# The first block taken tile by tile, the weights of the second unit loaded earlier, a key tile left unturned, and low parts reordered at three renewals and in the last chunk

## The diff under test

- First block: the low-rank rows are split, turned, multiplied and added tile by tile, as each of the four gathers lands, instead of after all four; the zeroing of their buffer goes from GpSimd to VectorE, four decay tables go before it on ScalarE and twelve behind it, and the first scaling on ScalarE and the first transposes come ahead of the second block's copy and product.
- VectorE copies the raw blocks and makes the value weights' low parts in another order, and adds one tile of the second block ahead of the first block's low parts.
- The weights of unit 1 are loaded in round 6 of the values, instead of after all rounds.
- Of the second four key tiles of a slot three are turned and scaled; the fourth is not used by the state.
- At the renewals, part or all of T4's low parts and the outputs' low parts go behind `add_u3` of the next unit.
- In the last chunk, the output weights go to buffers of their own after the unit, and the output's product and low parts go between the additions.

```diff
+        last_ow_hi, last_ow_lo = (w[:, 0:2, :].rearrange("p a n -> p (a n)") for w in (w_hi, w_lo))
...
+
+            return (last_ow_hi, last_ow_lo) if isinstance(y, int) and y == LAST else (ow_hi[:, :], ow_lo[:, :])
 
         def wait_apart(eng, semaphore, count, least=1):
...
                     sp.dma_start(wraw[:, :, :], attn_w[0].rearrange("k p n -> p k n")).then_inc(w_loaded, DMA)
                     sp.dma_start(ow_raw[:, :], wo[0]).then_inc(ow_loaded, DMA)
+                if r == 6:
+                    load_unit(1, weights_of(1, 0))
...
             sp.wait_ge(tab_stored, DMA)
-            load_unit(1, weights_of(1, 0))
-
             def load_table(c):
                 if not c.first:
                     wait_apart(sp, states, SCANS * c.s)
...
             nc.gpsimd.memset(b_raw, 0.0).then_inc(b_zeroed, 1)
-            nc.gpsimd.memset(a_parts[:, :, :].bitcast(F32), 0.0).then_inc(a_zeroed, 1)
...
+            def first_lora_rows(c):
+
+                act.wait_ge(gathered[c], DMA)
+                act.wait_ge(a_zeroed, 1)
+                for col in (0, 32):
+                    nc.scalar.copy(a_parts[:, BT * START[0] + c, col:col + RANK], a_tok[:, c, :]).then_inc(a_hi_done, 1)
+                act.wait_ge(a_turned, c + 1)
+                nc.scalar.copy(tile(aT, c), C[0:PARTS, c * P:(c + 1) * P]).then_inc(aT_ready, 1)
...
             def keep_lora_rows(n):
-                act.wait_ge(a_turned, n + 1)
-                if n:
-                    act.wait_ge(delta_done, BT * n)
-                nc.scalar.copy(aT[:, :], C[0:PARTS, :]).then_inc(aT_ready, 1)
+                act.wait_ge(a_turned, BT + n)
+                act.wait_ge(delta_done, BT * n)
+                nc.scalar.copy(aT[:, :], (KV if n == 1 else C)[0:PARTS, :]).then_inc(aT_ready, 1)
...
-                wait_some(act, y_done, HT * y)
-                nc.scalar.copy(ow_hi[:, :], ow_raw[:, :]).then_inc(ow_hi_done, 1)
+                if not isinstance(y, int) or y < LAST:
+                    wait_some(act, y_done, HT * y)
+                nc.scalar.copy(out_weights(y)[0], ow_raw[:, :]).then_inc(ow_hi_done, 1)
...
+            act.wait_ge(exponents, 4)
+            act.wait_ge(slope_in, DMA)
+            for h in range(4):
+                decay_table(h)
+            for c in range(BT):
+                first_lora_rows(c)
             for x in (0, 1):
                 split_v(x, 0)
-            act.wait_ge(exponents, 4)
-            act.wait_ge(consts_in, 2 * DMA)
-            for h in range(6):
-                decay_table(h)
-            lora_high(0)
-            keep_lora_rows(0)
-            for h in range(6, HEADS):
+            for h in range(4, HEADS):
                 decay_table(h)
             for x in (2, 3):
                 split_v(x, 0)
             lora_high(1)
+            normalise(0)
             keep_lora_rows(1)
-            normalise(0)
             xn_high(0)
...
-                nc.scalar.activation(k_tok[:, beta, :], (TK, A)[beta][:, :], ACT.Copy, scale=decay_k
+                cols = slice(0, (SCANS - BT if beta else BT) * P)
+                nc.scalar.activation(k_tok[:, beta, cols], (TK, A)[beta][:, cols], ACT.Copy, scale=decay_k
...
                 nc.scalar.activation(sg[:, 1, :], kk[:, 1, :], ACT.Silu).then_inc(f_silu, 1)
+                if last:
+                    cast_ow(LAST)
...
+            nc.vector.memset(a_parts[:, :, :].bitcast(F32), 0.0).then_inc(a_zeroed, 1)
...
+            first_lora_low(0)
+            for c in range(BT):
+                if c + 1 < BT:
+                    first_lora_low(c + 1)
+                add_deltas(0, (TK, O, Y, A), (c,))
+                statistics_early(0, (c,))
+            scale_and_shift(0)
             for x in (0, 1):
                 split_v(x, 0)
-            lora_low(0)
-            for c in range(BT):
-                add_deltas(0, turn_banks, (c,))
-                statistics_early(0, (c,))
             lora_low(1)
-            scale_and_shift(0)
             for x in (2, 3):
                 split_v(x, 0)
-            add_deltas(1, v_banks)
+            add_deltas(1, v_banks, (0,))
             xn_low(0)
+            add_deltas(1, v_banks, range(1, BT))
+            keep_raw(0)
             statistics_early(1)
             scale_and_shift(1)
             xn_low(1)
+            keep_raw(1)
             lora_low(2)
             add_deltas(2, turn_banks)
             statistics_early(2)
             for x in range(KC):
                 split_v(x, 1)
+            lora_low(3)
             scale_and_shift(2)
-            lora_low(3)
             add_deltas(3, turn_banks)
             xn_low(2)
+            keep_raw(2)
             statistics_early(3)
             scale_and_shift(3)
             xn_low(3)
-            for r in range(2, GROUPS + 1):
+            for x in range(KC):
+                split_v(x, 2)
+            keep_raw(3)
+            for r in range(3, GROUPS + 1):
                 for x in range(KC):
                     split_v(x, r)
...
-            def slot(i, k, half, late=NOTHING, gen=None, new_sums=(None, None)):
+            def carry(gen, low):
+
+                def lows(y):
+                    low_x(T4, staged(gen % 2, T4), gen, (1,))
+                    low(y)
+                return lows
+
+            def carry_chunk(y):
+                low_x(T4, staged(1, T4), 3)
+                o_low(y, 0)
+                o_low(y, 1)
...
                 add_u2(u)
                 add_u3(u)
+                if carried is not None:
+                    carried(c.s)
...
                 mask(c, 1)
                 scan(c, 0)
                 scan(c, 1)
-                if not c.first:
+                if gen is not None:
+                    low_x(T4, staged(gen % 2, T4), gen, (0,))
+                elif not c.first:
                     o_low(p.s, 1)
-                if gen is not None:
-                    low_x(T4, staged(gen % 2, T4), gen)
                 if c.even:
...
             slot(PAIRS - 1, 0, 0)
             slot(PAIRS - 1, 1, 0, gen=1)
-            for k in range(HEADS - 2):
+            slot(PAIRS, 0, 1, late_post(HEADS), carried=carry(1, lambda y: o_low(y - 2, 1)))
...
                     f_multiply(Chunk(0, 0), 1)
                 add_u3(u)
+                if carried is not None:
+                    carried(c.s - 1)
...
+                if static and half == 1 and j == CHUNKS - 1:
+                    add_outputs(c.s - 1, half, range(BT))
+                    f_multiply(c, 1)
+                    add_outputs(c.s - 1, half, range(BT, HT - 2))
+                    o_low(c.s, 0)
+                    add_outputs(c.s - 1, half, range(HT - 2, HT))
+                    o_low(c.s, 1)
+                    return
                 add_outputs(c.s - 1, 0 if static and j == 0 else half)
+                f_multiply(c, 1)
                 if gen is not None:
                     low_x(T3, staged(gen % 2, T3), gen, (1,))
-                    low_x(T4, staged(gen % 2, T4), gen)
-                f_multiply(c, 1)
+                    return
                 o_low(c.s, 0)
                 o_low(c.s, 1)
 
-            for j in range(CHUNKS - 1):
+            f_slot(0, 0, f_post(0), carried=carry(2, lambda y: o_low(y - 1, 1)))
+            for j in range(1, CHUNKS - 1):
                 f_slot(j, 0, f_post(j))
             f_slot(CHUNKS - 1, 0, gen=3)
-            f_slot(0, 1)
+            f_slot(0, 1, carried=carry_chunk)
...
+            def first_lora_rows(c):
+                pe.wait_ge(a_parts_done, c + 1)
+                pe.wait_ge(a_hi_done, 2 * (c + 1))
+                nc.tensor.transpose(C[0:PARTS, c * P:(c + 1) * P], a_parts[:, BT * START[0] + c, :].bitcast(F32),
+                                    ident[:, :]).then_inc(a_turned, 1)
+
+            def first_delta(c):
+                pe.wait_ge(aT_ready, c + 1)
+                pe.wait_ge(b_ready, 1)
+                nc.tensor.matmul((TK, O, Y, A)[c][:, :], tile(aT, c), loraB[:, :], start=True, stop=True
+                                 ).then_inc(delta_done, 1)
...
             pe.wait_ge(const_step, 3)
-            turn_lora_rows(0)
-            pe.wait_ge(aT_ready, 1)
-            pe.wait_ge(b_ready, 1)
-            deltas(turn_banks)
+            for c in range(BT):
+                first_lora_rows(c)
+                first_delta(c)
             pe.wait_ge(h_ready, BT)
             turn_lora_rows(1)
-            pe.wait_ge(aT_ready, 2)
+            turn_xn(0)
+            pe.wait_ge(aT_ready, BT + 1)
             deltas(v_banks)
-            turn_xn(0, by_tile=True)
...
-                for n in range(BT):
+                for n in range(SCANS - BT if beta else BT):
```

More of the change, by code:

```diff
@@ L149, in build @@
         v_banks = (A, B, ST, KV)
-        idx_in, consts_in, const_step, exponents = (
-            sem(n) for n in ("idx_in", "consts_in", "const_step", "exponents"))
+        idx_in, slope_in, consts_in, const_step, exponents = (
```

(91 more changed lines are left out.)

## The program it belongs to

```python
h = W[ids] + 2.0 * (lora_A.T[ids] @ lora_B.T)                   # 2048 x 512
# attention on layernorm(h), blocks of 64 in the reference, state kv per head
q, k, v = split(silu(x @ w_qkv.T))                              # 16 heads x 128
o_inter = (q * q_decay) @ kv
o_intra = ((q @ k.T) * diag_decay) @ v
kv = block_decay * kv + (k * k_decay).T @ v
out = norm_w * out * rsqrt(mean(out * out) + 1e-6)
h = h + (sigmoid(x @ w_gate.T) * out) @ w_out.T
# feed-forward on layernorm(h)
h = h + (silu(x @ w_gate2.T) * (x @ w_up.T)) @ w_down.T
```

## Where the time went without the edit

| | |
|---|---|
| median of 3 runs | 1647.53 us (1647.07 to 1647.61) |
| the profiled execution, its own time | 1646.93 us |
| its span in the profile | 1645.2 us |
| mean granted TensorE clock | 0.989 |
| busy: TensorE | 1591.5 us (97%) |
| busy: VectorE, GpSimd, ScalarE | 1085.2, 985.7, 732.2 us |

### One profiled run, no edit

How to read it: one execution, slowest core, us unless ns; L and a number is a source line. 1 busy time by engine, 2 the same in 40 slices (tenths; PEclk the granted TensorE clock), 3 DMA queues, 4 the chain that set the end, 5 groups by cost and what they waited for, 6 DMA issues and landing times.

```text
span 1645.2 us, 25036 instructions
## 1 busy us (share of the span) xinstructions
PE 1591.5 (97%) x8032; PEld 1338.9 (81%) x8032; DVE 1085.2 (66%) x1718; ACT 732.2 (45%) x1240; POOL 985.7 (60%) x1000
## 2 busy tenths in 40 slices
PE   4999989999999999999999999999999998999998
PEld 3778778888888888888888888888778886888886
DVE  5623115666666666755677666677998788877786
ACT  5444335444444446444546544463434434333332
POOL 4100117667656766876777667678786668566651
PEclk9999999999999999999999999999999999999999
DMA  6544532222122212131223122113221111411111
GB/s 206 176 141 142 167 106 65 62 64 67 57 61 63 68 57 61 48 123 61 77 68 94 52 64 68 59 62 122 65 96 52 56 48 39 154 57 49 53 51 64
DMA packets 97389, 133.41 MB, mean 81 GB/s; under 512 B 6128, under 2 KB 45040, under 8 KB 97312
## 3 DMA queue, kind: packets, MB, share of 16 engines
q1 hardware_dynamic: 96032, 128.10, 25.0%
q0 software_dynamic: 1280, 4.33, 0.8%
HBM read 100.93 MB, written 31.47 MB: 80 GB/s over the span
## 4 chain that ended last, share of the span: by engine, by line
PE 89%; DVE 6%; issue 2%; POOL 1%; ACT 1%; DMA 1%; POOLq 0%; SPq 0%; ACTq 0%; DVEq 0%
PE bank_b L1402 7%; PE bank_b L1404 7%; PE bank_b L1403 7%; PE bank_a L1402 5%; PE bank_a L1404 5%; PE bank_a L1403 5%; PE bank_c L1402 4%; PE bank_c L1404 4%; PE bank_c L1403 4%; PE bank_st L1549 3%; PE bank_st L1403 2%; PE bank_st L1402 2%; PE bank_st L1404 2%; PE bank_kv L1402 2%; PE bank_kv L1403 2%; PE bank_kv L1404 2%
## 5 line engine op out<-in xcount | busy, mean ns | idle before, releaser
L464 POOL TENSOR_TENSOR w_lo<-wsum,w_hi 128x512 fp32r<-128x512 f32 x160 | 214.5, 1341 | 107.5 <-ACT w_hi L715 63.6
L470 POOL TENSOR_TENSOR wsum<-wraw 128x256 f32<-128x256 f32 x80 | 62.2, 777 | 340.5 <-DMA wraw<-attn_w 285.5
L464 POOL TENSOR_TENSOR w_lo<-wraw,w_hi 128x512 fp32r<-128x512 f32 (+1 forms) x160 | 162.8, 1027 | 57.4 <-ACT w_hi L720 34.1
L1402 PE MATMUL bank_b<-xs_hi,w_hi 128*128 128x512 f32 x480 | 189.0, 394 | 7.6 <-DVE u L1190 6.4
L1404 PE MATMUL bank_b<-xs_hi,w_lo 128*128 128x512 f32 x480 | 188.6, 393 | 0.0
L1403 PE MATMUL bank_b<-xs_lo,w_hi 128*128 128x512 f32 x480 | 188.0, 392 | 0.0
L819 ACT CAST o_hi<-o 128x512 fp32r<-128x512 f32 x128 | 79.0, 617 | 146.6 <-DVE o L1328 105.5
L1402 PE MATMUL bank_a<-xs_hi,w_hi 128*128 128x512 f32 x320 | 129.4, 404 | 4.6 <-ACT u L741 4.6
L464 POOL TENSOR_TENSOR ow_lo<-ow_raw,ow_hi 128x512 fp32r<-128x512 f32 x64 | 89.4, 1397 | 68.3 <-ACT ow_hi L736 68.3
L715 ACT CAST w_hi<-wsum 128x512 fp32r<-128x512 f32 x80 | 49.9, 624 | 172.8 <-PE bank_c L1404 87.4
L1404 PE MATMUL bank_a<-xs_hi,w_lo 128*128 128x512 f32 x320 | 125.5, 392 | 0.0
(11 more groups left out here) (277 smaller groups left out, 4336.0 us busy)
## 6 DMA issues: line engine op xcount, KB each, us to landing
wraw<-attn_w SPq DMA_DIRECT2D x48, 512.0 KB, 3.8
v_store<-v_out SPq DMA_DIRECT2D x64, 256.0 KB, 2.2
v_toks<-v_store SPq DMA_DIRECT2D x32, 512.0 KB, 3.6
wraw<-ffn_w SPq DMA_DIRECT2D x32, 512.0 KB, 3.7
v_raw<-v_w SPq DMA_DIRECT2D x32, 256.0 KB, 4.0
ow_raw<-wo SPq DMA_DIRECT2D x32, 256.0 KB, 2.7
ow_raw<-wd SPq DMA_DIRECT2D x32, 256.0 KB, 2.6
tab<-t_store SPq DMA_DIRECT2D x32, 128.5 KB, 3.2
```

The lines of the kernel that those rows point to most:

```text
L464: return nc.gpsimd.tensor_tensor(to, x, y, ALU.subtract)
L470: nc.gpsimd.tensor_tensor(wsum[:, 2, :], wraw[:, 1, 0:256], wraw[:, 1, 256:512], ALU.add).then_inc(w_sum, 1)
L1402: nc.tensor.matmul(to, w[0], x[0], start=start, stop=False, skip_group_check=True)
```

## Timing with the edit

The edit saved 1.7% of the run time.

The changed kernel takes 1619.17 us (median of 4 runs, 1619.05 to 1620.42) against 1647.57 us on the same chip: a ratio of 0.9829, with a 95% interval of 0.9812 to 0.9846, or 28.4 us less.

A forecast was written before the change was run, and what follows sets the result against it. The prediction took TensorE, busy for 97% of the span, to bound the kernel. Its terms summed to 25.5 us, cut to 24.5 us for new waits and taken off 1647.5 us: 1623 us, between 1614 and 1633.

The forecast's parts named there:

- The start: First block: additions and statistics of three tiles run while later gathers land; estimated at 2 to 3 us.
- the first block's early tiles: First block handled tile by tile as gathers land: 2 to 3 us for the start.
- later waits of the stage: Waits of TensorE later in the first stage, not named one by one: another 1.5 us.
- the new limit: At the start ScalarE, with twelve decay tables still to make ahead of the first scaling, becomes the limit.
- the stage's term: First stage in all: 2 to 3 us for the start and 1.5 us for later waits, taken as 4 us.
- The earlier load of the second unit's weights: Ahead of the second unit: waits of 3.8 and 1.2 us end, with some time at a lower clock: 6 us.
- The key transposes: Thirty-two key transposes fall away, all on TensorE's path; four take 0.44 us: 3.5 us.
- The renewals: Three renewals: waits for VectorE's sums (3.0, 2.5 us) and ScalarE (4.6 us); 8 us of these and their slow matmuls.
- should fit behind two products: At each renewal VectorE's moved low parts and output parts, 1.5 to 3.5 us, should fit behind two products.
- last chunk: The 3.9 us wait for the output weights' low parts ends; additions on VectorE then set the pace: 4 us.
- new waits: Over the whole kernel, some of the 25.5 us sum turns into new waits, so 24.5 us is taken.

## Review

### Why the prediction was right, and which steps missed

The forecast was 1623 us between 1614 and 1633; 1619.17 us was measured. The main cause of the 28.4 us is that waits of TensorE were taken away or cut at four places, and with them the stretches at the lower clock that had followed: between the first product of values and the 20th of the 64 value tiles (6.8 us gained), ahead of the second unit (6.4 us), at the third renewal (4.1 us) and in the last chunk (4.3 us). Together these are 21.6 us of the profile's 27.9 us, 14.9 us of it idle time. The slots between the renewals, with a key transpose less in each, gave 4.0 us, and the first two renewals 2.1 us. For the first three places a run shows the cause: with VectorE's two moved orders put back the kernel took 9.7 us more, with the second unit's weights loaded late 8.1 us more, with VectorE's order at the renewals put back 5.2 us more (3.7 us of the profiled execution's 4.8 us at the third). The last chunk and the transposes were not put back alone; their shares rest on the two traces.

- The start was the step that failed. The prediction gave the first block's early tiles 2 to 3 us and later waits of the stage 1.5 us. Measured, the first product of values starts at 30.33 us instead of 30.52 us (29.08 to 30.33 us in six executions with the early tiles), and with the early tiles undone alone the 20th value tile is reached no later than with them, at 99.90 us against 100.06 us. The last of the four statistics does start 3.6 us sooner, at 16.50 us instead of 20.12 us. In the chain of waits after the change (start us, us, what) one sees it given back. Twelve decay tables on ScalarE, which the prediction had named as the new limit, and behind them the value weights and the second block's rows hold the first scaling until 21.95 us (23.84 before), and then the first block's low parts on VectorE wait for a product and an addition of the second block, which the prediction had left out:

```profile
17.04 3.13 ACT acc L758 x8
20.23 0.50 ACT acc L758
20.73 1.03 ACT v_hi L683 x2
21.94 0.24 DVE a_parts L1027
22.26 1.06 PE bank_kv L1487 x4
26.73 0.44 PE bank_a L1493
27.19 0.69 DVE rows L1042
27.89 0.37 DVE xs_lo L1121
```

- Yet the first stage gained 7.0 us, not 4 us, by two lines of VectorE's order that the prediction had priced only within its 1.5 us of "later waits", without naming them: the low part of the fourth block's low-rank rows ahead of the third block's normalising factors, and the low parts of the third round's value weights ahead of the fourth block's raw copies. That the stage's term came out at all is thus luck. With these two put back alone, waits of 2.2 and 3.2 us and two windows at a clock of 0.91 come back, and the stage is 7.7 us longer.
- The earlier load of the second unit's weights was predicted at 6 us; the stretch up to that unit gained 6.4 us, and with the load alone put back the unit comes 6.8 us later: 4.5 us idle, the rest clock.
- The key transposes were predicted at 3.5 us. The two stretches of 15 slots, which hold little else, gained 2.0 us each, where 15 transposes at 0.11 us come to 1.6 us; the rest is open.
- The renewals were predicted at 8 us and gave 6.2 us. That the moved low parts "should fit behind two products" holds in the main for the third, where 1.9 us of idle time and a clock of 0.83 went; with VectorE's order put back there and at the other two, the wait of 4.6 us for ScalarE is back and the kernel takes 1624.38 us. But 1.3 us of idle time there is new, a wait at P3 for VectorE's sum behind the four carried low parts. At the first two no idle time was saved (2.99 and 2.47 us before, 3.13 and 2.59 us after). The wait passed from VectorE's sum at P5 to a low part of GpSimd at P3, whose queue runs without a gap into it (GpSimd's instructions after the change):

```profile
652.40 3.02 POOL L508 TENSOR_TENSOR q_dec<-qq,tab 128x512 f32<-128x512 f32 x2
655.39 1.73 POOL L514 TENSOR_TENSOR ssq<-ssq,sq 128x512 f32<-128x512 f32 x1
657.08 2.95 POOL L469 TENSOR_TENSOR xs_lo<-xraw,xs_hi 128x512 fp32r<-128x512 f32 x2
```

  Moving that low part ahead on GpSimd took 0.6 us of idle time at each of the two, and moving the decayed queries ahead too 0.6 and 0.8 us; each time the wait went to whatever had been pushed back. That GpSimd's whole load there sets the end is the reading that fits most of what is left in both runs (with the queries moved, 0.8 us at the first renewal was a wait for VectorE's sum again); a run with less work on GpSimd was not made. The 0.9 and 1.2 us that these renewals did gain are the clock's, and not every execution has them: with the early tiles undone, at the same idle time, the two took 27.8 and 23.5 us, against 27.4 and 23.3 us before the change.
- In the last chunk 4 us were predicted and 4.3 us came. The wait of 3.9 us for the output weights' low parts is gone with the stretch at the lower clock behind it (0.91 in the window from 1620 us before, none after). VectorE then sets the pace, as predicted: the chain after the change ends with its last eight additions (start us, us, what):

```profile
1609.43 4.85 DVE acc L1265 x8
```

The terms came to 25.5 us and were cut to 24.5 us for new waits. That this lies so near 28.4 us is in part luck: the first stage gave 3.0 us more than its term, and for another reason, the renewals 1.8 us less, and the other three came within 0.5 us each.

### What to carry to other kernels

Follow an engine that works early through to the first instruction of the bottleneck engine: 3.6 us won on VectorE became 0.2 us at TensorE in the profiled execution, because ScalarE's queue and a later block's addition stood in between, and nothing that is clear of the spread at the 20th value tile. Two moved lines that ended waits in the middle of a stage were worth more than the whole rebuilt start. Where a wait has a stretch at the lower clock behind it, price both; and where the wait sits behind a queue that never rests, turning its order mostly chooses who waits.

### What the runs showed of the hardware

The stretch at the lower clock does not follow from the length of the wait alone. At the second renewal the changed kernel stood idle 2.59 us and kept a clock of 1.00; with the second unit's load put back, 2.57 us of idle time there came with a window at 0.92 and 1.5 us more. One execution of the kernel with the decayed queries moved ahead on GpSimd had a mean clock of 1.000 and a span of 1614.2 us, another of the same kernel 0.998 and 1617.2 us. The Trainium skill's page "TensorE: Matmul & The Clock Gate", section "What's actually happening", states that the clock is set by how busy the engine has been recently. The waits of two microseconds and more with a stretch behind them agree with it.

A long wait does not stand ahead of every stretch. In the window at 680 us of the changed kernel (a clock of 0.91) TensorE had waited 0.20 us only, behind sixteen matmuls of two columns (TensorE after the change; the matmul of 512 columns goes from 0.39 to 0.63 us):

```profile
693.46 0.39 PE L1467 MATMUL bank_b<-xs_hi,w_lo 128*128 128x512 f32 x1
693.69 1.84 PE L1657 MATMUL bank_tk<-ones,ssq 128*128 128x2 f32 x16
695.73 0.56 PE L1465 MATMUL bank_o<-ow_hi,o_hi 128*128 128x512 f32 x1 [0.20 <-POOL ow_lo L469]
696.09 0.63 PE L1466 MATMUL bank_o<-ow_lo,o_hi 128*128 128x512 f32 x1
```

This one was there before the change too (a clock of 0.91 in the window from 700 us). It costs about as much as one behind a wait: the 15 slots between the first two renewals took 423.8 to 424.0 us in the four executions of the changed kernel and its variants that have it and 422.4 to 422.6 us in the three that do not, and the second renewal, at 2.6 us of idle time, 23.5 to 23.6 us with a stretch and 22.0 us without.

VectorE's subtraction of two 128 x 512 operands in SBUF took 0.68 us at the least in the whole execution and up to 1.77 us in the stretch of the first renewal, while GpSimd worked on operands of the same size. VectorE after the change:

```profile
654.31 1.66 DVE L1159 TENSOR_TENSOR xs_lo<-acc,xs_hi 128x512 fp32r<-128x512 f32 x1
655.89 1.77 DVE L1258 TENSOR_TENSOR o_lo<-o,o_hi 128x512 fp32r<-128x512 f32 x1
657.59 0.68 DVE L1236 TENSOR_TENSOR qq<-bank_b,u 128x512 f32<-128x512 f32 x1
```

The third, which reads one operand from PSUM, took 0.68 us while GpSimd made a low part. The Trainium skill's page "SBUF — State Buffer", section "SBUF: two separate sides", states that VectorE with two inputs in SBUF and GpSimd reading SBUF take turns on a shared port for whole instructions; these rows agree with it.
